# First attention of a four-part transformer kernel: the value products computed feature-major, with column sums on the same engine

### What does this kernel compute?

```python
x = x + _L0_attn_ref(_layernorm(x), norm_w, Wq, Wkv, Wo, q_gamma, k_gamma)
...
# inside _L0_attn_ref: b sequences, n = 256 tokens, 16 heads of 64 features
sim = jnp.einsum('bhid,bhjd->bhij', q, k)
sim = jnp.tanh(sim / SOFTCLAMP) * SOFTCLAMP
sim = sim * DIM_HEAD ** (-0.5)
attn = jax.nn.softmax(sim, axis=-1)
out = jnp.einsum('bhij,bhjd->bhid', attn, v)
out = out.transpose(0, 2, 1, 3).reshape(b, n, HEADS * DIM_HEAD)
return out @ Wo
```

### What was edited?

In a_values the values become the stationary operand (128 x 64) and the probabilities move (256 columns). The two heads of a pair write the two halves of the partitions (0 to 63 and 64 to 127) of the output. The softmax sums come from the same number of matmuls once more, with a constant matrix of ones as the stationary operand, so that each sum stands on all 64 partitions of its head. The outputs thus arrive with the features on the partitions; VectorE takes the reciprocal of 128 x 256 sums, multiplies, and writes aoT directly. The step a_turn_out with its transposes and copies is gone from all engines, a_out waits for the products instead, and the last mixture steps of the order (m_down:1,6 and m_up:1,15) now stand behind a_out:1 and b_norm. Left out below are the declarations of semaphores and the tables of steps.

```diff
--- before.py
+++ after.py
@@ -97,7 +97,7 @@
     m_router:0 m_top_a:0 m_up:0,0 m_top_b:0 a_scores:3 a_values:1 m_up:0,1 a_scores:4 m_top_c:0 m_down:0,0
     m_up:0,2 a_values:2 a_scores:5 a_values:3 m_down:0,1 a_scores:6 m_up:0,3 m_down:0,2 a_values:4 m_up:0,4
     a_scores:7 m_down:0,3 a_centre:1 m_up:0,5 a_values:5 m_down:0,4 m_up:0,6 a_values:6 m_down:0,5 m_up:0,7
-    m_down:0,6 m_up:0,8 a_values:7 m_down:0,7 a_turn:1 a_turn_out:0 a_turn_out:1 m_down:0,8 l_norm a_out:0
+    m_down:0,6 m_up:0,8 a_values:7 m_down:0,7 a_turn:1 m_down:0,8 l_norm a_out:0
     a_qk:1,0,0 l_turn_x a_qk:1,0,1 a_qk:1,1,0 l_project a_scale:1,0,0 a_qk:1,1,1 l_scores:0 a_v:2 l_scores:1
     a_v:3 a_pairs:1,0,0 a_scale:1,0,1 l_theta:0 l_exp:0 a_pairs:1,0,1 l_theta:1 a_scale:1,1,0 l_turn:0
     a_scale:1,1,1 l_exp:1 l_values:0 l_turn:1 a_pairs:1,1,0 l_values:1 a_pairs:1,1,1 l_turn_out l_out
@@ -105,8 +105,8 @@
     a_scores:11 a_values:9 m_top_b:1 m_up:1,1 m_top_c:1 a_scores:12 m_up:1,2 a_values:10 a_scores:13
     m_down:1,0 m_up:1,3 a_norm:0+ a_values:11 m_up:1,4 a_scores:14 m_up:1,5 m_down:1,1 m_up:1,6 a_values:12
     m_up:1,7 a_scores:15 m_down:1,2 m_up:1,8 a_values:13 m_up:1,9 m_down:1,3 m_up:1,10 m_down:1,4 m_up:1,11
-    a_values:14 m_up:1,12 a_centre:0+ m_down:1,5 m_up:1,13 a_values:15 m_up:1,14 a_turn:0+ a_turn_out:2
-    m_down:1,6 m_up:1,15 a_turn_out:3 a_out:1 b_norm+ m_down:1,7
+    a_values:14 m_up:1,12 a_centre:0+ m_down:1,5 m_up:1,13 a_values:15 m_up:1,14 a_turn:0+ a_out:1
+    b_norm+ m_down:1,6 m_up:1,15 m_down:1,7
 """
 
 
@@ -174,6 +174,7 @@
         gamma = sb("gamma", [P, HP])
         ident = sb("ident", [P, P])
         half_neg = sb("half_neg", [P, 2 * H])
+        ones = sb("ones", [P, DH])
         iota8 = sb("iota8", [P, 8])
         A_COLS, B_COLS = 8192, 6144
         arena = sb("arena", [P, A_COLS + B_COLS])
@@ -188,13 +189,13 @@
 
 
         raw = arena[:, 0:4096].rearrange("p (t n) -> p t n", t=2)
-        ao = raw[:, :, 0:INNER]
+        a_share = raw[:, :, 0:SEQ]
         aoT = raw[:, :, INNER:2 * INNER]
         qT = arena[:, 4096:6144].rearrange("p (j n) -> p j n", j=HP)
         kT = arena[:, 6144:8192].rearrange("p (j n) -> p j n", j=HP)
         pT = sb("pT", [P, 3, 2, 2, SEQ])
         sq = pT[:, 0:2, :, :, :].rearrange("p a b c d -> p a (b c d)")
-        vx = sb("vx", [P, 2, H, DH + 1])
+        vx = sb("vx", [P, 2, H, DH])
         xin = sb("xin", [P, T, D])
         xn_a = sb("xn_a", [P, 2, D])
         xTh_a = sb("xTh_a", [P, SEQ], F32R)
...
@@ -553,31 +551,22 @@
                 pe.wait_ge(p_ready.sem, p_ready.at(i, g + 1))
                 if j:
                     pe.wait_ge(o_normed.sem, o_normed.at(i, g))
-                for qc in range(2):
-                    for e in range(2):
-                        c0 = (qc * 2 + e) * (DH + 1)
-                        for kc in range(2):
-                            last = pe.matmul(bank(A_OUT)[:, c0:c0 + DH + 1], pT[:, g % 3, e, kc, qc * P:qc * P + P],
-                                             vx[:, kc, 2 * j + e, :], start=(kc == 0), stop=(kc == 1))
+                for sums in range(2):
+                    for kc in range(2):
+                        for e in range(2):
+                            last = pe.matmul(bank(A_OUT)[e * DH:e * DH + DH, sums * SEQ:sums * SEQ + SEQ],
+                                             ones[:, :] if sums else vx[:, kc, 2 * j + e, :], pT[:, g % 3, e, kc, :],
+                                             start=(kc == 0), stop=(kc == 1))
                 last.then_inc(o_psum.sem, 1)
 
-            def a_turn_out(i, t):
-                b = t // 2
-                if t % 2 == 0:
-                    pe.wait_ge(o_normed.sem, o_normed.at(i, HP * (b + 1)))
-                    pe.wait_ge(tanh_done.sem, tanh_done.at(i, HP * (b + 1)))
-                for j in range(HP):
-                    last = pe.transpose(bank(t % 2 * 2 + j // 4)[:, j % 4 * P:j % 4 * P + P],
-                                        ao[:, t % 2, j * P:j * P + P], ident[:, :])
-                last.then_inc(aoT_psum.sem, 1)
-
             def a_out(i, b):
 
-                for t in (2 * b, 2 * b + 1):
-                    pe.wait_ge(aoT_act.sem, aoT_act.at(i, t + 1))
-                    pe.wait_ge(aoT_dve.sem, aoT_dve.at(i, t + 1))
+                pe.wait_ge(o_normed.sem, o_normed.at(i, HP * (b + 1)))
+                if b == 0 or i + 1 < UNITS:
+                    pe.wait_ge(a_xT.sem, a_xT.at(i, b + 2))
+                for t in range(2):
                     for j in range(HP):
-                        last = pe.matmul(bank(A_OUT)[:, t % 2 * D:t % 2 * D + D], aoT[:, t % 2, j * P:j * P + P],
+                        last = pe.matmul(bank(A_OUT)[:, t * D:t * D + D], aoT[:, t, j * P:j * P + P],
                                          WF[:, C_WO + j * D:C_WO + j * D + D], start=(j == 0), stop=(j == HP - 1))
                 last.then_inc(wo_psum.sem, 1)
 
...
@@ -774,7 +765,7 @@
             def a_v(i, t):
                 for half in range(2):
                     act.wait_ge(v_psum.sem, v_psum.at(i, 2 * t + half + 1))
-                    act.activation(vx[:, t % 2, 8 * half:8 * half + 8, 0:DH], bank(half).rearrange("p (h d) -> p h d", h=8),
+                    act.activation(vx[:, t % 2, 8 * half:8 * half + 8, :], bank(half).rearrange("p (h d) -> p h d", h=8),
                                    ACT.Copy).then_inc(v_copied.sem, 1)
 
             def a_pairs(i, b, part, half):
@@ -804,10 +795,6 @@
                 if g % HP == HP - 2:
                     exponent(i, g + 1)
 
-            def a_turn_out(i, t):
-                act.wait_ge(aoT_psum.sem, aoT_psum.at(i, t + 1))
-                act.activation(aoT[:, t % 2, 0:512], bank(t % 2 * 2), ACT.Copy).then_inc(aoT_act.sem, 1)
-
             def f_project(i):
                 act.wait_ge(f_proj.sem, f_proj.at(i, 1))
                 act.activation(fq[:, :], bank(B_TWO), ACT.Copy, scale=FD ** -0.5).then_inc(fq_ready.sem, 1)
...
@@ -960,17 +947,12 @@
 
             def a_values(i, g):
                 j = g % HP
-                o = bank(A_OUT, 4 * (DH + 1)).rearrange("p (m d) -> p m d", d=DH + 1)
+                o = bank(A_OUT)
                 dve.wait_ge(o_psum.sem, o_psum.at(i, g + 1))
-                link(chain_a, i, dve.reciprocal(rd_a[:, g % 2, :], o[:, :, DH]))
-                dve.tensor_tensor(ao[:, :, j * P:j * P + P].rearrange("p q (e d) -> p q e d", e=2),
-                                  o[:, :, 0:DH].rearrange("p (q e) d -> p q e d", e=2),
-                                  rd_a[:, g % 2, :].rearrange("p (q e) -> p q e", e=2).unsqueeze(3).broadcast_to([P, 2, 2, DH]),
-                                  ALU.mult).then_inc(o_normed.sem, 1)
-
-            def a_turn_out(i, t):
-                dve.wait_ge(aoT_psum.sem, aoT_psum.at(i, t + 1))
-                dve.tensor_copy(aoT[:, t % 2, 512:1024], bank(t % 2 * 2 + 1)).then_inc(aoT_dve.sem, 1)
+                link(chain_a, i, dve.reciprocal(a_share[:, g % 2, :], o[:, SEQ:2 * SEQ]))
+                dve.tensor_tensor(aoT[:, :, j * P:j * P + P], o[:, 0:SEQ].rearrange("p (t q) -> p t q", t=2),
+                                  a_share[:, g % 2, :].rearrange("p (t q) -> p t q", t=2), ALU.mult)\
+                   .then_inc(o_normed.sem, 1)
 
             def a_out(i, b):
                 dve.wait_ge(wo_psum.sem, wo_psum.at(i, b + 1))
@@ -1183,13 +1165,14 @@
 
 
             dve.memset(half_neg[:, :], -0.5).then_inc(consts_ready, 1)
-            dve.memset(vx[:, :, :, DH:DH + 1], 1.0).then_inc(o_normed.sem, 1)
+            dve.memset(ones[:, :], 1.0).then_inc(ones_ready, 1)
+            dve.memset(touch_a[:, :], 1.0).then_inc(o_normed.sem, 1)
             dve.memset(fv[:, :, FD:FD + 1], 1.0)
             dve.memset(lv[:, :, D:D + 1], 1.0)
-            dve.memset(touch_a[:, :], 1.0).then_inc(x2_ready.sem, 1)
+            dve.memset(iota8[:, 0:1], 0.0).then_inc(x2_ready.sem, 1)
             dve.memset(touch_b[:, :], 1.0).then_inc(m1.y_added.sem, 1)
             dve.memset(comb[:, :, :], 0.0).then_inc(m0.y_added.sem, 1)
-            for e in range(8):
+            for e in range(1, 8):
                 dve.memset(iota8[:, e:e + 1], float(e))
             dve.wait_ge(setup_dma[-1], 16)
 
...
```

More of the change, by code:

```diff
@@ L207, in program @@
         rn = sb("rn", [P, 2, 2 * H])
-        rd_a = sb("rd_a", [P, 2, 4])
         xa = sb("xa", [P, T, D])
@@ L272, in program @@
         consts_ready = semaphore("consts_ready")
+        ones_ready = semaphore("ones_ready")
         x_loaded = Signal("x_loaded", 32)
@@ L301, in program @@
         o_normed = Signal("o_normed", 2 * HP, before=1)
-        aoT_psum = Signal("aoT_psum", T)
-        aoT_act = Signal("aoT_act", T)
-        aoT_dve = Signal("aoT_dve", T)
         wo_psum = Signal("wo_psum", 2)
@@ L742, in _ @@
             pe.wait_ge(ident_ready, 1)
+            pe.wait_ge(ones_ready, 1)
             def weights(i, k):
@@ L751, in _ @@
```

(4 more changed lines are left out.)

### What does the profiler show before the change?

One profiled execution on the slowest core, in us unless ns is written; L12 is line 12 of the kernel. 1 busy time (PEld: TensorE's weight loads), 2 busy tenths in 40 slices (PEclk: granted clock), 3 DMA queues, 4 the chain that ended last, 5 costly groups with the idle time before them and its releaser, 6 DMA issues.

```text
span 3296.6 us, 49966 instructions
## 1 busy us (share of the span) xinstructions
PE 2966.7 (90%) x19680; PEld 2514.3 (76%) x19680; DVE 2169.4 (66%) x5623; ACT 1461.4 (44%) x2305; POOL 489.2 (15%) x246
## 2 busy tenths in 40 slices
PE   5899999999999999999998999989899998999977
PEld 4677777877777877777877778877777877777765
DVE  4467676676767667676676766667676676767655
ACT  3445454444544344354444544355454354445322
POOL 1211111011111011111011111011111011111000
PEclk8899899898999999899999999999999899999968
DMA  2000000000000000000000000000000000000000
GB/s 96 4 1 2 6 3 6 2 1 6 3 6 3 3 4 2 6 3 6 2 2 6 2 6 3 2 4 3 6 3 6 1 3 6 3 6 1 2 3 4
DMA packets 19400, 19.22 MB, mean 6 GB/s; under 512 B 1120, under 2 KB 17888, under 8 KB 19040
## 3 DMA queue, kind: packets, MB, share of 16 engines
q1 hardware_dynamic: 19168, 16.03, 1.5%
HBM read 11.84 MB, written 4.19 MB: 5 GB/s over the span
## 4 chain that ended last, share of the span: by engine, by line
PE 77%; DVE 10%; ACT 8%; issue 2%; POOL 2%; DMA 0%; SPq 0%; POOLq 0%; DVEq 0%; ACTq 0%
PE PS L480 26%; PE PS L560 14%; PE PS L738 11%; PE PS L546 5%; PE PS L532 5%; PE PS L645 4%; PE PS L580 4%; POOL prs L457 2%; PE PS L570 2%; PE PS L622 2%; PE PS L631 2%; DVE ss L944 1%; ACT arena L821 1%; ACT pT L772 1%; ACT arena L768 1%
## 5 line engine op out<-in xcount | busy, mean ns | idle before, releaser
L891 ACT ACTIVATE arena<-PS 128x512 f32<-128x512 f32 x400 | 238.5, 596 | 662.6 <-PE PS L480 662.2
L560 PEld LDWEIGHTS PS<-vx,pT 128*128 128x128 f32 x4096 | 493.2, 193 | 40.0 <-issue 20.5
L560 PE MATMUL PS<-vx,pT 128*128 128x65 f32 x4096 | 497.6, 275 | 4.8 <-DVE arena L966 3.3
L738 PE MATMUL PS<-WF,arena 128*128 128x128 f32 x3200 | 414.4, 279 | 3.3 <-DVE xr L1180 1.7
L452 POOL TENSOR_TENSOR rn<-ss,half_neg 128x16 f32<-128x16 f32 x128 | 375.3, 2950 | 277.3 <-DVE ss L945 277.3
L738 PEld LDWEIGHTS PS<-WF,arena 128*128 128x128 f32 x3200 | 384.3, 192 | 41.8 <-issue 29.2
L480 PE MATMUL PS<-xTh,WH 128*128 128x512 f32 x864 | 384.7, 445 | 26.1 <-DVE xTh L990 19.9
L1159 DVE SCALAR_TENSOR_TENSOR arena<-arena,PS 128x512 f32<-128x512 f32 x400 | 275.1, 688 | 200.7 <-ACT arena L891 197.5
L457 POOL TENSOR_TENSOR prs<-parg,half_neg 128x8 f32<-128x8 f32 (+1 forms) x64 | 74.6, 1166 | 2090.2 <-DVE parg L1047 969.8
L798 ACT ACTIVATE pT<-PS 128x1024 f32<-128x1024 f32 x256 | 258.4, 1021 | 278.0 <-PE PS L546 276.8
L1180 DVE SCALAR_TENSOR_TENSOR xr<-PS,comb,xr 128x128 f32<-128x128 f32 x1024 | 287.6, 343 | 109.3 <-PE PS L738 108.6
(11 more groups left out here) (150 smaller groups left out, 4595.4 us busy)
## 6 DMA issues: line engine op xcount, KB each, us to landing
xin<-in_x SPq DMA_DIRECT2D x32, 128.0 KB, 2.1
out_x<-xr SPq DMA_DIRECT2D x16, 256.0 KB, 2.3
arena<-in_wr SPq DMA_DIRECT2D x7, 512.0 KB, 6.3
WF<-in_wf SPq DMA_DIRECT2D x1, 2240.0 KB, 14.5
arena<-in_wr SPq DMA_DIRECT2D x2, 578.0 KB, 7.3
arena<-in_wr SPq DMA_DIRECT2D x1, 196.0 KB, 7.7
arena<-in_wr SPq DMA_DIRECT2D x1, 144.0 KB, 6.2
VEC<-in_vec SPq DMA_DIRECT2D x1, 128.0 KB, 3.3
```

The source lines that it names most:

```text
L560: last = pe.matmul(bank(A_OUT)[:, c0:c0 + DH + 1], pT[:, g % 3, e, kc, qc * P:qc * P + P], vx[:, kc, 2 * j + e, :], start=(kc == 0), stop= ...
L738: last = pe.matmul(bank(B_ONE)[:, t * P:t * P + P], hid[:, s % 4, t * P:t * P + P], WF[:, m.down_col(s):m.down_col(s) + D], start=(j == 0) ...
L891: act.activation(th[:, s % 2, :], bank(B_TWO), ACT.Tanh, scale=0.5).then_inc(m.th_ready.sem, 1)
```

### How fast was the old version?

| | before |
|---|---|
| median of 3 runs | 3306.49 us (3296.59 to 3311.56) |
| profiled execution | 3298.42 us, span 3296.6 us |
| mean granted TensorE clock | 0.948 of full speed |
| PE (TensorE matmul) busy | 2966.7 us, 90% of the span |
| PEld (weight load, overlaps PE) busy | 2514.3 us, 76% |
| DVE (VectorE) busy | 2169.4 us, 66% |
| ACT (ScalarE) busy | 1461.4 us, 44% |
| POOL (GpSimd) busy | 489.2 us, 15% |
| chain that ended last | PE 77%, DVE 10%, ACT 8%, issue 2%, POOL 2% |

### Did it help?

New time over old: 1.073, so slower.

The kernel became slower: 3544.39 us (median of 4 runs, 3536.18 to 3555.44) against 3303.18 us for the kernel before (here the median of 4 runs too), a ratio of 1.073 with a 95% interval of 1.069 to 1.077. The profiled execution of the change has a span of 3553.6 us and a mean granted TensorE clock of 0.936 (before: 3296.6 us and 0.948).

What follows compares the result with a forecast made beforehand. The prediction took TensorE to bound the kernel where the change acts, with VectorE becoming the limit beside the first mixture. 3306 + 46 (TensorE alone) + 160 (VectorE's delays) gave 3510 us, 8 times in 10 between 3330 and 3800 us.

Steps and rivals of the forecast that it cites:

- TensorE alone: TensorE's own work: 113 us more over 256 a_values steps, 67 us of transposes gone, together +46 us.
- delays through VectorE's longer reciprocals: Reciprocals delay the mixture's products and sequence ends wait for the last product: 9 to 11 us a unit, about 160 us.
- the overlap: In the a_values step, column halves overlap as the score step's row halves do: 16 instructions take 2.14 us, 0.44 us more.
- the 67 us of transposes that go: The 512 TensorE instructions of the transposes disappear, which saves 67 us.
- The forecast's other branch: Column halves don't overlap: up to 4.3 us a step, 550 us more on TensorE, VectorE's part hidden, about 3800 us.
- The reciprocal's price: On VectorE in a_values, 7.5 ns a column: 252 more columns add 1.9 us a step, 484 us over 256 steps.
- VectorE becomes the limit beside the first mixture: In the stretch of eight a_values steps, VectorE gets 31.88 + 15.1 = 47 us of work in 44 us.
- the overflow: Beside the first mixture, VectorE's 47 us of work exceed the stretch's 44 us.
- this lateness: VectorE works in order, so the reciprocal delays the mixture's products, for whose buffers TensorE waits; within the 160 us.
- the wait at the end of each sequence: The end of each sequence now waits for the last product; part of the 9 to 11 us a unit.

### Why was the prediction right in its sum, and where its reasons were wrong?

The forecast was 3510 us, slower, and the kernel took 3544 us against 3303. The sum had two terms: TensorE alone +46 us, and delays through VectorE's longer reciprocals +160 us.

**The main cause.** The change is slower by 241 us because TensorE waits for VectorE in two places and part of its work runs at the slower clock behind the waits: it stands still 205 us longer and is busy 52 us longer in the profiled executions. First, every value step now has a reciprocal of 256 columns, 1755 ns instead of 181 ns, in front of the product that frees the output bank and of the mixture's work behind it. With the last mixture steps back in their old places, so that the reciprocals alone were left, the kernel was 5.4% slower than before. Second, the last mixture steps of a unit were moved behind the next unit's normalisation, and TensorE waits 5.2 us in 15 of the 16 units for their product. With the reciprocal cut to two columns, so that this was left, the kernel was 4.6% slower; with the same steps moved in the old kernel, 4.6% too. With both taken away, 0.44%.

**TensorE's own part: the overlap was right, the size too high.** The forecast took the new value step from the score step, whose row halves overlap, at 2.14 us against the old 1.70 us, and with the 67 us of transposes that go it came to 46 us more work. The column halves overlap too, and the step takes 1.88 us. 256 times 0.18 us is 46 us, less than the 67 us, so TensorE's work shrank where the forecast let it grow. In the kernel without the two causes TensorE was busy 9 us less than before and stood still 19 us longer: without the transposes it comes sooner to a down projection and waits there for VectorE, 17.7 us in all where it was 1.7. The time was 13 us above that of the kernel before. The forecast's other branch, in which the halves run one after the other at 4.3 us a step, did not come about. Its 3800 us were also added up wrong: (4.3 - 1.70) x 256 - 67 is 599 us on top of 3306, about 3905.

**The reciprocal's price: right, a little high.** The forecast took 7.5 ns a column from reciprocals of two and four columns. (1755 - 181) / 252 is 6.2 ns; VectorE got 403 us of added work and not 484. The Trainium skill, "VectorE: DVE Perf Modes", section "First, the fixed hardware budget", says that the reciprocal is an iterative divide with a repeat count of 8. The trace agrees that it is dearer than an ordinary pass, since the product of the same width takes 424 ns; the count of 8 no run here shows.

**The effect of the reciprocals: near in size, with luck, and wrong in form.** The forecast said that VectorE becomes the limit beside the first mixture, with 47 us of work in 44 us, and put the cost at 9 to 11 us a unit, 160 us in all. The 3 us by which that stretch overflows don't make 9 to 11 us a unit; the rest was an estimate that rested on no row. The reciprocals cost 164 us when the order is the old one (1.0540 - 1.0044, of 3297 us) and 91 us on top of the moved steps (1.0731 - 1.0455). And VectorE is not full. The stretch from the first score step to the next projections, beside the first mixture, in the change (microseconds, then busy time of TensorE, its weight loads, VectorE, ScalarE and GpSimd, then the granted clock and the DMA):

```profile
1081.18:1140.23 59.05, 52.60 (x369) 37.48 (x369) 48.95 (x125) 22.06 (x35) 2.20 (x3) 1.00 0.00 1
```

and the same stretch of the kernel before:

```profile
996.96:1050.87 53.91, 51.95 (x386) 45.24 (x385) 38.55 (x127) 23.29 (x37) 2.12 (x3) 1.00 0.00 1
```

VectorE is busy 48.95 of 59.05 us, 83%, and TensorE stands still 6.5 us at full clock where it stood still 2.0. The waits tell where the time comes from: a reciprocal and its product take 2.2 us in VectorE's fixed sequence, TensorE waits for that product up to 2.5 us (78 us in all, 4 before) when the next value step or transpose follows at once, and the mixture's products and additions behind it come late. The forecast had this lateness too, and the wait at the end of each sequence; both held, the overflow did not.

**The step that failed: the order was not priced.** The change moves the last mixture steps of a unit, and the forecast's sum had no term for it. VectorE does a unit's last products after a_out, the normalisation and its wait for GpSimd; TensorE has nothing left to do in front of the down projection that needs them and waits 5.2 us in 15 units, 1.4 in the last. With the steps moved back the changed kernel went from a ratio of 1.073 to 1.054, 63 us. So the sum came out close because its errors made up for one another: 13 us without either cause where the forecast had 46 for TensorE alone, 164 us for the reciprocals where it had 160, and 63 us that were not in it. That these three add up to the measured 241 us proves nothing, as each is the step from one measured kernel to the next; taken in the other sequence the moved steps cost 136 us and the reciprocals 91.

**Why the moved steps cost 136 to 154 us alone and 63 us beside the reciprocals.** Of the time in which TensorE stands still each cause brings its own: over the kernel without either, 83 us for the moved steps, 105 us for the reciprocals, 187 us for both. The 83 us can be read off the waits, but for 2: 78 us for the mixture's last product, 30 us of the output projection for the next unit's split input and 10 us before the projections that follow come in, and 37 us of waiting at the start of the next unit go. The rest is the clock. TensorE's busy time grows by 60 us with either cause and by 61 us with both. The clock record of these traces has two levels, full and half (2.4 and 1.2 GHz), and a down projection takes 1.71 us at the one and 3.43 us at the other, so half of the busy time at half clock is taken here as time that the clock cost. TensorE was busy at half clock for 282 us without the causes, 392 us with the moved steps, 397 us with the reciprocals and 369 us with both: half of the increase is 55, 58 and 43 us. The moved steps alone in the old kernel took it from 298 to 499 us, half of which answers to the 101 us by which TensorE was busy longer; the change as a whole went from 298 to 369 us, 35 of its 52 us. So each cause alone already brings the slow work, and both together bring no more of it: of the 453 us at half clock with both, 84 us fell on time in which TensorE stood still anyway, against 58 and 52 us with one. Why the slow stretches fall so was not settled.

### What carries over to other kernels?

Where a change turns one division per row into one at every element, price the division at the new width on the engine that does it: here 6.2 ns a column, in front of work that another engine waits for. A change in the order of steps is a change of its own and wants a term of its own: ask of every step that is moved back which engine in sequence now reaches it only behind a wait for someone else. A busy share under 100%, 83% here, doesn't say that an engine delays nobody; read how long the product that another engine needs next takes to come. And work taken off an engine comes back as waiting where the next step's input isn't there yet: of the transposes' 67 us, 16 us did.

### What did the runs show of the hardware?

The column halves of TensorE overlapped fully: inside the new value step two half-array float32 instructions of 256 columns start every 216 ns, the pace of one full-array instruction of that width in the same trace. The sixteen of a step took 1.88 us to the next step's start, 0.94 us for each eight, where the score step with its row halves took 1.07 us for eight.

A short wait can cost more than itself. Behind the 5.2 us of idleness at the end of a unit TensorE ran at half clock (1.2 instead of 2.4 GHz), and a down projection took 3.43 us instead of 1.71. In the old kernel with nothing but the last steps moved, TensorE stood still 53 us longer and was busy 101 us longer with the same instructions. The slow stretches also fall differently in one and the same stage. Two units of the changed kernel, from the first projections to the first score step, in the view by windows (columns as above, the clock third from the end):

```profile
1038.97:1081.18 42.21, 36.41 (x232) 29.75 (x231) 25.04 (x38) 21.95 (x40) 11.53 (x4) 0.92 0.02 7
1250.92:1299.15 48.23, 42.40 (x233) 35.82 (x232) 25.02 (x38) 22.03 (x40) 11.53 (x4) 0.78 0.02 6
```

The same stage takes 42.2 us at a clock of 0.92 and 48.2 us at 0.78. TensorE stands still 5.8 us in either unit, so the 6 us between the two are the clock alone. The Trainium skill, "TensorE: Matmul & The Clock Gate", describes in its section "HAM oscillation — how this bites in real kernels" a clock that falls when TensorE waits and rises again, over and over within one kernel. The two lines agree that it falls and rises.
